# Semaphores of four layers: cleared by SyncE one layer later and handed on, instead of in a block of their own

**Profile.** One profiled execution on the slowest core, in us unless ns is written; L12 is line 12 of the kernel. 1 busy time (PEld: TensorE's weight loads), 2 busy tenths in 40 slices (PEclk: granted clock), 3 DMA queues, 4 the chain that ended last, 5 costly groups with the idle time before them and its releaser, 6 DMA issues. The chain is left out here.

```text
span 1362.3 us, 35045 instructions
## 1 busy us (share of the span) xinstructions
PE 1148.7 (84%) x14041; PEld 817.2 (60%) x14041; DVE 929.0 (68%) x1959; ACT 612.8 (45%) x1310; POOL 552.3 (41%) x537
## 2 busy tenths in 40 slices
PE   7999999964799998578989889898996647999970
PEld 4667777753688886235555555555554436888860
DVE  6778887757756565657778695968756276655646
ACT  3343343413355554153737355564634233555544
POOL 3333333202477775314161432415141014777750
PEclk9999999987799999687999999999999778999995
DMA  8122222009643332100000001000000095333339
GB/s 306 62 97 95 94 94 79 33 0 370 192 170 103 102 104 82 62 31 3 32 4 32 7 29 34 3 33 3 1 3 3 3 379 185 105 102 105 101 97 350
DMA packets 50684, 125.68 MB, mean 92 GB/s; under 512 B 7648, under 2 KB 26976, under 8 KB 47712
## 3 DMA queue, kind: packets, MB, share of 16 engines
q1 hardware_dynamic: 36896, 86.20, 17.7%
q0 software_dynamic: 13632, 37.24, 8.7%
HBM read 79.63 MB, written 43.78 MB: 91 GB/s over the span
## 5 line engine op out<-in xcount | busy, mean ns | idle before, releaser
L1108 POOL DMA_INDIRECT ffn_xs<-xn_rows,ffn_from_row x142 | 137.6, 969 | 122.2 <-DVE ffn_second_y_at L1490 79.5
L1116 POOL DMA_INDIRECT y_rows<-ffn_ys,ffn_to_row x142 | 140.2, 987 | 55.3 <-issue 35.8
L1271 PE MATMUL ffn_ps_h<-ffn_w_high,ffn_xst 128*128 x568 | 156.2, 397 | 0.7 <-issue 0.7
L1518 DVE TENSOR_TENSOR ffn_act_in<-ffn_silu_g,ffn_ps_h 128x256 f32<-128x256 f32 x142 | 59.8, 421 | 139.9 <-ACT ffn_silu_g L1150 139.9
L1150 ACT ACTIVATE ffn_silu_g<-ffn_ps_h 128x256 f32<-128x256 f32 x142 | 54.5, 384 | 145.4 <-PE ffn_ps_h L1271 145.4
L1291 PE MATMUL ffn_ps_o<-ffn_w,ffn_act_t 128*128 x284 | 116.4, 433 | 0.5 <-DVE ffn_act_t L1523 0.5
L1271 PEld LDWEIGHTS ffn_ps_h<-ffn_w_high,ffn_xst 128*128 128x128 f32 x568 | 97.5, 190 | 18.9 <-issue 1.2
L1870 POOL TENSOR_TENSOR rec_mixed_w<-rec_mixed_w,rec_xnt 128x512 f32<-128x512 f32 x16 | 17.2, 1090 | 212.4 <-DVE rec_mixed_w L2671 212.4
L1271 PE MATMUL ffn_ps_h<-ffn_w_low,ffn_xst 128*128 x284 | 89.5, 397 | 0.0
L643 DVE TENSOR_TENSOR ret_probs<-ret_score,ret_causal 128x2048 f32<-128x2048 f32 x32 | 73.3, 2292 | 18.2 <-PE ret_score L484 18.2
L1293 PE MATMUL ffn_ps_o<-ffn_w,ffn_act_t 128*128 x284 | 79.0, 278 | 0.0
(11 more groups left out here) (353 smaller groups left out, 2894.1 us busy)
## 6 DMA issues: line engine op xcount, KB each, us to landing
home<-y_rows SPq DMA_DIRECT2D x30, 512.0 KB, 4.8
w_split<-home SPq DMA_DIRECT2D x24, 512.0 KB, 4.2
ffn_w_high<-w_split SPq DMA_DIRECT2D x8, 1024.0 KB, 9.8
ffn_w_low<-w_split SPq DMA_DIRECT2D x8, 1024.0 KB, 10.3
ffn_w<-w_split SPq DMA_DIRECT2D x8, 1024.0 KB, 14.7
home<-in_f_w SPq DMA_DIRECT2D x12, 512.0 KB, 6.2
xn_rows<-home SPq DMA_DIRECT2D x12, 512.0 KB, 10.8
out<-x SPq DMA_DIRECT2D x8, 512.0 KB, 5.5
```

The source lines that it names most:

```text
L1108: pool.indirect_dma_start(xs[:, n % SLOTS, :], None, xn_rows[:], bass.IndirectOffsetOnAxis(ap=from_row[:, n:n + 1], axis=0)) \
L1116: pool.indirect_dma_start(y_rows[:], bass.IndirectOffsetOnAxis(ap=to_row[:, m:m + 1], axis=0), ys[:, m % SLOTS, :], None).then_inc(ys_stor ...
L1271: mm = pe.matmul(ps_h[:, u % 2, :], one_pass(xst[:, u % 2, part, k, :]), one_pass(w1[w_part][k][:, bass.ds(e, E_COLUMNS)]), start=(part + ...
L1518: dve.tensor_tensor(act_in[:, u % 2, :], silu_g[:, u % 2, :], ps_h[:, u % 2, FF:2 * FF], ALU.mult) \
```

**Timings so far.**

- time, median of 3 runs: 1364.03 us (1363.96 to 1365.25)
- profiled execution, its own time: 1364.07 us
- span of that execution: 1362.3 us
- TensorE busy: 1148.7 us (84%)
- VectorE busy: 929.0 us (68%)
- ScalarE busy: 612.8 us (45%)
- GpSimd busy: 552.3 us (41%)
- TensorE clock granted, mean: 0.935 of full speed

**Task.**

```python
def reference(x, ...):
    x = x + retention(layernorm(x), ...)          # 16 heads, decay mask, group norm, gate
    x = x + experts(layernorm(x), Wg, bg, w1, w2) # 8 experts, the best 2 for each of 4096 tokens
    x = x + recurrence(layernorm(x), ...)         # RWKV-6 style state, 16 heads
    x = x + experts(layernorm(x), Wg, bg, w1, w2) # the same weights again
    return x
```

**Modification.** The function that opens a semaphore now keeps it in a list and in a scope that the caller hands in. The scope of retention's semaphores ends after ffn1, so that ffn1 takes other numbers and the recurrence takes retention's; the scope of ffn1's ends after the recurrence, so that ffn2 takes ffn1's. The three clearing blocks are gone. In ffn1 SyncE clears retention's semaphores after it has issued the loads of the recurrence's weights, ahead of its wait for the scattered rows; in the recurrence it clears ffn1's before anything else. The semaphores of the recurrence and of ffn2 are cleared by nobody.

```diff
--- before.py
+++ after.py
@@ -49,7 +49,7 @@
 MOMENT_STEPS = 7
 
 
-def retention(nc, d, x, x_loaded, x_stats, w_split, home):
+def retention(nc, held, semaphores, d, x, x_loaded, x_stats, w_split, home):
     with ExitStack() as ctx:
         def sb(name, shape, dt=F32):
             return ctx.enter_context(nc.sbuf_tensor("ret_" + name, shape, dt))
@@ -58,7 +58,8 @@
             return ctx.enter_context(nc.psum_tensor("ret_" + name, shape, F32))
 
         def sem(name):
-            return ctx.enter_context(nc.semaphore("ret_" + name))
+            semaphores.append(held.enter_context(nc.semaphore("ret_" + name)))
+            return semaphores[-1]
 
         PAIR = 2 * HD
         GROUPS = P // PAIR
@@ -818,7 +819,7 @@
 Y_ROWS = SPILL + NTILES * P
 
 
-def experts(nc, d, x, ln_stats, w_split, name, xn_rows, y_rows, xs_loaded, ys_stored, home, weight, rec_loaded, first_rows, out=None):
+def experts(nc, held, semaphores, used, d, x, ln_stats, w_split, name, xn_rows, y_rows, xs_loaded, ys_stored, home, weight, rec_loaded, first_rows, out=None):
 
 
 
@@ -836,10 +837,9 @@
         def ps(n, shape):
             return ctx.enter_context(nc.psum_tensor(f"{name}_{n}", shape, F32))
 
-        semaphores = []
 
         def sem(n):
-            semaphores.append(ctx.enter_context(nc.semaphore(f"{name}_{n}")))
+            semaphores.append(held.enter_context(nc.semaphore(f"{name}_{n}")))
             return semaphores[-1]
 
         CHOICES = TOPK * TILES
@@ -1014,27 +1014,6 @@
                                                                                                           ROUNDS * CHOSEN + 37)
 
         with nc.Block() as block:
-            @block.gpsimd
-            def _(pool):
-                for s in semaphores[0::4]:
-                    pool.sem_clear(s)
-
-            @block.sync
-            def _(sp):
-                for s in semaphores[1::4]:
-                    sp.sem_clear(s)
-
-            @block.scalar
-            def _(act):
-                for s in semaphores[2::4]:
-                    act.sem_clear(s)
-
-            @block.vector
-            def _(dve):
-                for s in semaphores[3::4]:
-                    dve.sem_clear(s)
-
-        with nc.Block() as block:
 
             @block.sync
             def _(sp):
@@ -1057,6 +1036,9 @@
                     sp.wait_ge(h_in_psum, 2 * UNROLL)
                     sp.dma_start(home[:, 0:width(B_WEIGHTS)], d["b_weights"]).then_inc(rec_loaded, 16)
                     sp.dma_start(home[:, width(B_WEIGHTS):REC_COLUMNS], d["b_shapes"]).then_inc(rec_loaded, 16)
+
+                for s in used:
+                    sp.sem_clear(s)
                 for u in range(SLOTS):
                     sp.wait_ge(ys_stored[u], 16 * len(range(u, NTILES, SLOTS)))
                 if out is None:
@@ -1604,9 +1586,8 @@
 CHUNKS = B * CPB
 
 
-def recurrence(nc, d, x, x_stats, y_rows, home, weight, rec_loaded, first_rows, name="rec"):
+def recurrence(nc, held, semaphores, used, d, x, x_stats, y_rows, home, weight, rec_loaded, first_rows, name="rec"):
     with ExitStack() as ctx:
-        semaphores = []
 
         def sb(n, shape, dt=F32):
             return ctx.enter_context(nc.sbuf_tensor(f"{name}_{n}", shape, dt))
@@ -3031,10 +2994,17 @@
         rec_loaded = ctx.enter_context(nc.semaphore("rec_loaded"))
 
         first_rows = [ctx.enter_context(nc.semaphore(f"first_rows{h}")) for h in range(2)]
-        retention(nc, d, x, x_loaded, x_stats, w_split, home)
-        experts(nc, d, x, x_stats, w_split, "ffn1", xn_rows, y_rows, *moves["ffn1"], home, weight, rec_loaded, first_rows)
-        recurrence(nc, d, x, x_stats, y_rows, home, weight, rec_loaded, first_rows)
-        experts(nc, d, x, x_stats, w_split, "ffn2", xn_rows, y_rows, *moves["ffn2"], home, weight, rec_loaded, first_rows, out=out)
+
+        with ExitStack() as of_experts:
+            experts1 = []
+            with ExitStack() as of_retention:
+                first = []
+                retention(nc, of_retention, first, d, x, x_loaded, x_stats, w_split, home)
+                experts(nc, of_experts, experts1, first, d, x, x_stats, w_split, "ffn1", xn_rows, y_rows, *moves["ffn1"], home,
+                        weight, rec_loaded, first_rows)
+            recurrence(nc, ctx, [], experts1, d, x, x_stats, y_rows, home, weight, rec_loaded, first_rows)
+        experts(nc, ctx, [], [], d, x, x_stats, w_split, "ffn2", xn_rows, y_rows, *moves["ffn2"], home, weight, rec_loaded,
+                first_rows, out=out)
 
 
 # ---- launch: one core ----
```

**Forecast.** At the borders every engine was taken to stand still, so each returns the time between VectorE's two releases: 1.2 + 0.6 + 1.2 = 3.0 us, giving 1361.1 us, with a range of 1359.8 to 1362.6 us.

**Outcome.** The kernel needs nearly the same time, 0.43% less.

The changed kernel takes 1358.24 us (median of 20 executions, 1353.11 to 1364.17); the kernel before, beside it, takes 1365.08 us (median of 20, 1357.12 to 1375.68). The ratio is 0.9957 with a 95% interval of 0.9941 to 0.9974, that is, some 6 us faster (3.5 to 8). Forecast were 3.0 us.

A forecast was written before the change was run, and what follows sets the result against it.

The forecast's parts named there:

- the size of the borders: At the three layer borders: time between VectorE's two releases comes back, 1.2 us, 0.6 us and 1.2 us.
- a wait for the load: Border to the recurrence: only about 0.6 of 1.8 us gained, the rest waiting for the first rows' load.
- the moved clears: SyncE clears 51 semaphores in the first expert layer, 43 in the recurrence, while waiting anyway; nothing added to the end.
- all that follows moves up by that much: At both expert layers' borders: first moments and loads start with the block, so everything later shifts by about 1.2 us each.
- the sum made of it: Whole kernel: the three border gains add to 3.0 us, giving 1361.1 us, just past 0.2%.
- the rival: TensorE's clock at 0.87 instead of 0.89, 306.52 to 680 us: costs about 7 us, about 1368 us; slower by over 0.2%: 0.04.

**Why the prediction was right on the borders and wrong on the time.**

**The cause of the outcome.** The change gains in two parts. The three borders between layers became 2.9 us shorter, by the barrier releases and first instructions of the two traces (1.15, 0.6 and 1.13 us). The rest, 2 to 3 us on average, comes from the recurrence, whose computing instructions the change leaves alone: without the clearing block ahead of it about a third of the executions are of a fast kind, in which TensorE is granted 2.4 GHz earlier there. In the trace of the changed kernel the first 100 us from TensorE's first matmul of the recurrence had a granted clock of 0.87, and the recurrence took 531.8 us; before, it was 0.79 and 539.6 us.

How often the fast kind occurs is inferred from the mean clock of each execution, since only eleven executions left a trace: in these, a fast recurrence goes with 0.937 or more, a slow one with 0.935 or less. Over 44 executions of the changed kernel, 15 had a mean clock of 0.936 or more and averaged 1355.6 us; the other 29 averaged 1361.8 us, 3.0 us under the kernel before beside them, which is about the length of the borders (2.4 us with the limit at 0.934, 3.7 us at 0.937). All 44 together stand 5.1 us under their neighbours. With a clearing block ahead of the recurrence, and otherwise nothing added, 5 of 102 executions reached 0.936; without, 18 of 56.

**Right: the size of the borders.** 1.2 + 0.6 + 1.2 = 3.0 us were forecast from the releases and from the landing of the recurrence's first rows; 2.9 us were measured. Most of the 1.8 us at the recurrence did turn into a wait for the load (1.3 us of it in the trace).

**Right: the moved clears cost nothing that shows.** SyncE's 51 and 43 clears took 2.9 and 2.4 us where nothing waits for it. With all clearing blocks put back, and the clears left on SyncE too, the kernel took 1364.67 us beside 1363.81 us of the kernel before.

**Wrong: "all that follows moves up by that much", and the sum made of it.** The sum was the length of the borders, 3.0 us, and had no term for a layer that becomes shorter or longer by starting earlier. The step holds for a stage that runs the same wherever it starts. The recurrence does not, and it gave the 2 to 3 us that the sum lacked. TensorE is idle for 12.6 us at its border in the trace of the changed kernel and 13.2 us before, the clock falls to 1.2 GHz in that time, and the rise came 8.1 us after its first matmul there, 10.3 us before. That the place of the start matters without any block was shown by delaying the first work of the recurrence in the changed kernel by zeros on VectorE: 0.6 us later, about what the block costs there, it took 1364.07 us, and 2.0 us later only 1357.82 us, beside 1362.66 us with no delay. The step between the two delays, 5.1 us on average, is far beyond its error of 1.0 us; that 2.0 us of delay gain over none is not shown. The traces of 2.0 us and of 0.6 us have the rise 8.5 and 11.4 us after the first matmul, and a recurrence of 534.6 and 539.0 us.

The Trainium skill, "TensorE: Matmul & The Clock Gate", section "What's actually happening", says that the window in which the gate judges TensorE's activity is free-running and does not reset when a kernel starts, and that the slow phase varies from run to run. The traces agree as far as they go: the same changed kernel had its rise 8.1 and 11.1 us after the same matmul in two executions, which took 1358.97 and 1368.12 us. The same section of the Trainium skill puts the ramp penalty, for modeling, at under 1% of a typical kernel span and advises against fitting a count of slow matmuls. Here the two kinds differ by 6.2 us, 0.5%: under 1%, and as large as the change itself.

**Wrong: the sign of the rival, and the range.** The prediction named TensorE's clock only as the way to a slower time, by a lower clock from 306.52 to 680 us, that is, in the first expert layer and the beginning of the recurrence; the clock moved the other way (0.91 instead of 0.89 in a stretch of the same length). The range of 1359.8 to 1362.6 us held no gain from the clock, and was narrower than the single executions of either kernel spread (11 us and more).

**Open.** What TensorE must have done by the earlier rise for the fast kind to follow was not found. Running 22 transposes ahead of its first matmul made the clock rise early, but it fell again, and the kernel took 1369.90 us beside 1368.24 us. Why about a third of the executions are of the fast kind is open too. So is the first layer, which took 310.7 us in one trace of the changed kernel and 306.6 us in another: TensorE's first matmuls ran at half the pace for longer in the first of them, the mean clock does not show it, and how often it happens is not known.

**What to carry to other kernels.**

Price the removal of a barrier by the release times on either side of it, and ask what the next engine waits for behind it: here 2.9 us of 4.1 were left. Then see whether TensorE falls to the lower clock at that place: if it does, the stage behind it can have two lengths, and a small shift can change how often each occurs: here a block that delayed the recurrence by 0.6 us did (5 of 102 executions of the fast kind with it, 18 of 56 without). In such a kernel compare the distributions and granted clocks of many executions, not two traces, and try a short delay there as well as a shorter border.

**What the runs showed of the hardware.**

- A longer delay need not cost more: ahead of the recurrence, 2.0 us of zeros on VectorE left the changed kernel at 1357.82 us, 0.6 us at 1364.07 us.
- A row of clears is not free on the engine that runs it: each was recorded with 25 to 34 ns on SyncE, but 51 of them took 2.9 us, some 58 ns from one to the next. In the recurrence's clearing block of the kernel before, 1.8 us between the releases at 546.0 and 547.8, the clears of GpSimd and VectorE run almost to its end, so that most of the block went to them and not to the barrier behind:

```profile
L1815 POOLq EVENT_SEMAPHORE_RANGE_CLEAR  x17: 44/44/44, 546.0 to 547.5; - x17
L1830 DVEq EVENT_SEMAPHORE_RANGE_CLEAR  x16: 55/55/55, 546.1 to 547.4; - x16
```

- The granted clock can miss a slow stretch at the start of a trace: it read 1.00 from 11 to 19 us in two traces in which the same four matmuls took 1.96 and 3.75 us.
- Mean clock and time go together: over all kernels here an execution with 0.01 more of mean granted clock was about 8 us shorter (a line fitted to the executions with an offset for each kernel).
